# Residual rows weighed in place during the expert stage, in a fused attention and mixture-of-experts layer

### What does this kernel compute?

```python
x = layernorm(x + attention(x))            # 16 blocks of 512 rows, 128 features
# feed-forward part, over all 8192 rows
residual = x
a = layernorm(residual) * nw + nb
combine, dispatch = top1_gate(a, wg, capacity=1024)          # 8 experts
h = gelu(einsum('ecm,emi->eci', dispatch(a), inter_w) + inter_b)
moe = combine(einsum('eci,eim->ecm', h, output_w) + output_b)
res = gelu(a @ res_inter_w + res_inter_b) @ res_output_w + res_output_b
coef = softmax(a @ res_coef)                                 # two numbers a row
out = layernorm(x + (res * coef[:, :1] + moe * coef[:, 1:] + residual))
```

### Which lines change?

The first three blocks' rows are multiplied by their coefficient in `rows` itself, by twelve operations of ScalarE in the expert stage (tiles 1 to 12, between the third and the fourth gelu), where they were written to `y0` at the beginning of the last stage. ScalarE waits at the start of the expert stage until all coefficients are there and all rows have been scattered. The buffers of the last stage are laid out in another order and without the pad; VectorE waits for the end of the experts' first products before it writes `y1`.

```diff
                 act.wait_ge(moe_zeroed, 64)
+                act.wait_ge(s_ready, NB)
+                for k in range(2):
+                    act.wait_ge(scattered[k], 16 * J * NB // 2)
                 in_high(0, 0)
...
+                def weigh_kept(b, j):
+                    act.activation(rows[:, b, j, 0:D], rows[:, b, j, 0:D], ACT.Copy, scale=coef_all[:, b, j, 3:4])\
+                        .then_inc(y0_ready, 1)
...
                     if real(t):
                         gelu(t, e, k, 2)
+                        if 0 < t <= EARLY * J:
+                            weigh_kept((t - 1) // J, (t - 1) % J)
                         gelu(t, e, k, 3)
...
-                act.wait_ge(s_ready, NB)
-                for b in range(EARLY):
-                    weigh(b, b % 2)
                 res_high(act, EARLY + 2, EARLY % 2)
...
                     for j in range(J):
+                        kept = rows[:, b, j, 0:D] if b < EARLY else y0[:, b % 2, j]
                         ve.scalar_tensor_tensor(y1[:, k, j], r[:, j * D:(j + 1) * D], coef_all[:, b, j, 0:1],
-                                                y0[:, b % 2, j], ALU.mult, ALU.add).then_inc(y1_ready, 1)
+                                                kept, ALU.mult, ALU.add).then_inc(y1_ready, 1)
...
+                ve.wait_ge(in_done, IC * NT)
                 for b in range(EARLY):
                     first(b, b)
...
-            place.enter_context(nc.sbuf_tensor("pad", [P, 6144], F32))
-            moe = place.enter_context(nc.sbuf_tensor("moe", [P, 4, J, D], F32))
-            y0 = place.enter_context(nc.sbuf_tensor("y0", [P, 2, J, D], F32))
             y1 = place.enter_context(nc.sbuf_tensor("y1", [P, 4, J, D], F32))
             y2 = place.enter_context(nc.sbuf_tensor("y2", [P, 2, J, D], F32))
             res = place.enter_context(nc.sbuf_tensor("res", [P, 2, J, D], F32))
+            moe = place.enter_context(nc.sbuf_tensor("moe", [P, 4, J, D], F32))
+            y0 = place.enter_context(nc.sbuf_tensor("y0", [P, 2, J, D], F32))
```

More of the change, by code:

```diff
@@ L135, in build @@
         y1_ready = sem("y1_ready")
+        y0_ready = sem("y0_ready")
+        in_done = sem("in_done")
         def wait(eng, s, n):
@@ L957, in experts @@
             sL_ready = sem("sL_ready")
-            in_done = sem("in_done")
             h_ready = sem("h_ready")
@@ L1191, in residual @@
             moe_loaded = [sem(f"moe_loaded{i}") for i in range(4)]
-            y0_ready = sem("y0_ready")
             y2_ready = sem("y2_ready")
```

### What does the profiler show before the change?

How to read it: one execution, slowest core, us unless ns; L and a number is a source line. 1 busy time by engine, 2 the same in 40 slices (tenths; PEclk the granted TensorE clock), 3 DMA queues, 4 the chain that set the end, 5 groups by cost and what they waited for, 6 DMA issues and landing times. The chain is left out here.

```text
span 416.4 us, 8065 instructions
## 1 busy us (share of the span) xinstructions
PE 394.7 (95%) x2284; PEld 316.5 (76%) x2284; DVE 331.7 (80%) x1158; ACT 309.4 (74%) x634; POOL 281.3 (68%) x291
## 2 busy tenths in 40 slices
PE   8899999999999999987989999999999899999990
PEld 7567777767667777755888888888877689999990
DVE  4657898888888888876428999999996378898985
ACT  3878777787877777878748787887877887777760
POOL 4245677888888878775450466666757729999992
PEclk9999999999999999999899999999999999999996
DMA  8671244441121111400023232432211033334312
GB/s 242 245 259 52 78 172 172 178 166 67 43 63 56 33 34 32 133 6 8 7 81 105 86 108 53 132 115 86 65 39 45 14 127 101 103 106 142 110 52 76
DMA packets 27087, 39.49 MB, mean 95 GB/s; under 512 B 4718, under 2 KB 10861, under 8 KB 27042
## 3 DMA queue, kind: packets, MB, share of 16 engines
q1 hardware_dynamic: 22656, 34.71, 25.3%
q0 software_dynamic: 4096, 4.08, 3.4%
q10 hardware_dynamic: 290, 0.18, 0.2%
HBM read 22.16 MB, written 21.23 MB: 104 GB/s over the span
## 5 line engine op out<-in xcount | busy, mean ns | idle before, releaser
L1117 POOL DMA_INDIRECT moe_dram<-e_out,s_in x64 | 66.9, 1045 | 51.8 <-ACT e_out L1065 35.8
L236 POOL DMA_INDIRECT slots_dram<-rows,slot_all x64 | 63.3, 989 | 37.1 <-DVE slot_all L707 22.6
L180 PEld LDWEIGHTS bank<-res_out,h 128*128 128x128 f32 x480 | 61.6, 191 | 6.2 <-ACT bank L208 1.5
L180 PE MATMUL bank<-res_out,h 128*128 128x128 f32 x480 | 62.5, 275 | 1.1 <-ACT bank L208 1.1
L408 PE MATMUL bank<-probT,x_in 128*128 128x512 f32 x128 | 57.8, 593 | 0.8 <-issue 0.8
L561 ACT ACTIVATE prob<-bank,nmax 128x512 f32<-128x512 f32 x64 | 43.3, 686 | 19.9 <-DVE nmax L668 19.9
L169 ACT ACTIVATE h<-bank,vecs 128x512 f32<-128x512 f32 x64 | 43.1, 683 | 19.0 <-PE bank L164 18.8
L1054 ACT ACTIVATE h<-bank,vecs 128x512 f32<-128x512 f32 x64 | 43.9, 690 | 14.0 <-PE bank L1004 10.4
L1274 POOL TENSOR_SCALAR res<-y,mean,rs 128x128 f32<-128x128 f32 x56 | 48.1, 869 | 2.4 <-issue 2.0
L1158 DVE TENSOR_TENSOR hL<-h,hH 128x512 fp32r<-128x512 f32 x64 | 45.9, 717 | 2.2
L587 ACT ACTIVATE probT<-bank 128x512 f32<-128x512 f32 x64 | 35.9, 594 | 11.1 <-PE bank L448 10.8
(11 more groups left out here) (162 smaller groups left out, 1019.5 us busy)
## 6 DMA issues: line engine op xcount, KB each, us to landing
slots_dram<-empty_t SPq DMA_DIRECT2D x4, 1056.0 KB, 7.2
s_in<-slots_dram SPq DMA_DIRECT2D x16, 264.0 KB, 2.7
xt_in<-x_T SPq DMA_DIRECT2D x16, 256.0 KB, 3.4
x_in<-x_tok SPq DMA_DIRECT2D x16, 256.0 KB, 2.7
moe_dram<-zero_t SPq DMA_DIRECT2D x4, 1024.0 KB
moe<-moe_dram SPq DMA_DIRECT2D x16, 256.0 KB, 2.8
out<-res SPq DMA_DIRECT2D x14, 256.0 KB, 2.0
wi_in<-inter_w SPq DMA_DIRECT2D x8, 256.0 KB, 3.1
```

The costliest lines, as they stand in the source:

```text
L180: mm = pe.matmul(R, h2[:, u, c, j * P:(j + 1) * P], res_out[:, c], start=False, stop=(c == IC - 1), skip_group_check=True)
L236: po.indirect_dma_start(out=slots_dram, out_offset=bass.IndirectOffsetOnAxis(ap=slot_all[:, b, j:j + 1], axis=0), in_=rows[:, b, j], in_of ...
L1117: po.indirect_dma_start(out=moe_dram, out_offset=bass.IndirectOffsetOnAxis(ap=s_in[:, t % RING, j, D:D + 1].bitcast(U32), axis=0), in_=e_o ...
```

### How fast was the old version?

| what | value |
|---|---|
| time, median of 3 runs | 418.33 us |
| time of the profiled execution | 418.19 us |
| its span in the profile | 416.4 us |
| TensorE matmul busy over the span | 394.7 us (95%) |
| VectorE, ScalarE, GpSimd busy over the span | 331.7, 309.4, 281.3 us |
| window 206 to 318 us: TensorE, VectorE, ScalarE, GpSimd busy | 110.43, 99.59, 86.00, 62.83 of 112 us |
| window 330 to 350 us: the same | 18.90, 14.02, 16.64, 11.47 of 20 us |
| window 390 to 405 us: the same | 15.00, 13.11, 10.57, 14.50 of 15 us |

### What was predicted before the run?

TensorE was taken to bound the kernel where the change acts, with GpSimd last to be ready at the end; about 0.3 us plus perhaps 0.1 of GpSimd's gaps gave 418.33 - 0.4 = 417.9 us, range 416.8 to 419.0.

### What happened to the run time?

About level: a run takes 0.28% less time than it did.

| what | before | after |
|---|---|---|
| median over 20 runs each | 418.36 us | 417.31 us |
| ratio after to before | | 0.9972, 95% interval 0.9961 to 0.9982 |
| time of the profiled execution | 418.19 us | 415.98 us |
| its span in the profile | 416.4 us | 414.2 us |
| window 330 to 350 us: TensorE busy | 18.90 of 20 us | 20.00 of 20 us |

The change makes the kernel faster by 1.17 us of 418.36 (0.28%; by the interval 0.75 to 1.63 us). The runs of each kernel fall into two groups, a shorter one with the higher mean granted clock (where it is on record) and a longer one; the medians are 417.09 and 418.46 us before, 415.99 and 417.56 after (419.80, 423.44 and 422.21 us left out), so like against like the gain is 1.10 and 0.90 us.

The account below looks back on a forecast made before the run.

Parts of the forecast that it names:

- The operations fit into the expert stage: Expert stage: one ScalarE operation of about 0.32 us per tile fits the 0.68 us gap before the fourth gelu.
- The new waits at the beginning of the expert stage are hidden: Before the first weights: about 1 us of new waits disappears in ScalarE's 2.38 us idle before the first transpose.
- TensorE gains about 1.1 us in the last stage: Last stage: with 3.83 us off ScalarE, TensorE's 1.10 us wait for a bias vanishes and it runs about 1.1 us earlier.
- GpSimd limits what reaches the end: End of the last stage: GpSimd becomes the last to be ready, so little of TensorE's 1.1 us reaches the end.
- GpSimd's start does not move: Last stage: GpSimd's start hangs on the expert rows coming back from memory, which the change doesn't move.
- GpSimd's own gain is "perhaps 0.1": Last stage: GpSimd normalises without a real pause from 341, so its small gaps give perhaps 0.1 us.
- 0.3 us of slack at its end: Before VectorE's last block: GpSimd's norm of block 13 ended at 405.77, VectorE began at 406.05, so about 0.3 us is gained.
- The rival that would have made the kernel slower: Expert stage: weighing delays a needed gelu 0.3 us in twelve tiles, about 421.9 us; slower by over 0.5% had chance 0.08.

### Why the prediction had the mechanism and not the size

**The main cause.** The kernel became faster by 1.17 us (0.75 to 1.63) because twelve ScalarE operations, 3.83 us in one row, no longer stand at the beginning of the last stage, where rounded inputs, gelus and biases were wanted from the same engine. The weighing in place alone, with the buffers where they were, took 416.76 us (ratio 0.9969); the new places of the buffers alone took 418.28 us (0.9993); and with twelve operations of the same size, whose results nobody reads, put back on ScalarE at that place of the changed kernel the time was 418.08 us (1.0010). The new layout does nothing for the time by itself.

**The operations fit into the expert stage: right.** The prediction said that a single operation of about 0.32 us, the twelfth part of a row of twelve, fits into the 0.68 us that ScalarE waited before each fourth gelu. With the operation in front of it the fourth gelu still waited 0.40 us, so the gap lost 0.28 us: the share in the row was the right size, a little high. (Over all gelus of the stage ScalarE's idle time fell from 14.0 to 10.6 us, which is 0.28 us for each of the twelve operations.) The operation alone lasts 0.40 us, but it starts at 263.42, 0.11 us before the third gelu has ended. On this the Trainium skill, page "ScalarE: Activation LUTs", section "What ACT_TABLE_LOAD costs", says that a `[128, N]` activation costs a fixed part plus 0.833 ns an element, and that activations back to back overlap by some 93 ns. The trace agrees on the overlap with its 0.11 us.

**The new waits at the beginning of the expert stage are hidden: right.** They held ScalarE 0.76 us, where about 1 us was forecast, and its idle time before the first tile went from 2.38 to 1.51 us.

**TensorE gains about 1.1 us in the last stage: right, somewhat low.** Its wait of 1.10 us for a bias is gone, and it finishes 1.49 us earlier, counted from ScalarE's bias of the last expert tile.

**GpSimd limits what reaches the end: right.** In the changed kernel VectorE waits 0.36 us for GpSimd before the last block, where it waited for nothing before; and 1.57 us more work on GpSimd in the middle of the stage brought the changed kernel back to 418.31 us, about 1.0 us of it reaching the end. So of TensorE's 1.49 us only 0.92 reached that point in the traces.

**GpSimd's start does not move: true on balance, and that was luck.** The prediction said that GpSimd's start hangs on the expert rows coming back from memory, which the change doesn't move. Its first square root, with which its first norm begins, did come 16.55 us after the bias of the last expert tile before and 16.56 after. But the last scatter of those rows ended 0.69 us later, and from there the square root followed 0.68 us sooner. With the weighing in place and the buffers where they were the scatters were not late, and the start came at 15.77 us. Why the rows are back sooner after the last scatter (6.61 to 6.88 us in the three traces without the backlog on ScalarE, 7.43 to 7.84 in the three with it) is open.

**GpSimd's own gain is "perhaps 0.1": this step failed.** The prediction took GpSimd's chain as fixed, called it without a real pause, and added 0.3 us of slack at its end to 0.1 us of small gaps: 0.4 us. The slack was sized well (0.25 us were gained there). But the chain from the first square root to the last norm on GpSimd became 0.68 us shorter, not 0.1. Most of that stood in the trace of before: ScalarE's late input made VectorE wait 1.36 us at 346.11, the variance came late at 350.37, and GpSimd stood idle 0.46 us before its third square root at 350.62. That idle time is gone, and two square roots are 0.09 us shorter each. GpSimd's idle time was read as a share of the stretch (14.5 of 15 us at the end), not followed to what ended each gap at the beginning of the stage; the same backlog that held TensorE held GpSimd too. With 0.68 in place of 0.1 the sum is 0.25 + 0.68 = 0.93 us, 417.4 us, against 417.31 measured.

**The forecast of 417.9 us, range 416.8 to 419.0, mostly within 0.5%.** The time lies in the range, 0.28% below before, and the gain is nearly three times the 0.4 us that were forecast. The rival that would have made the kernel slower, a weighing that delays a gelu in twelve tiles, did not come: TensorE was busy 110.30 of the 112 us from 206 to 318, where it had been 110.43.

**What the other half of the change costs, and what stays open.** The trace gives 0.92 us for the change, the runs at like clock 0.90 and 1.10. With the weighing in place but the buffers where they were, so that VectorE writes its first `y1` later, the runs give 1.32 and 1.17 us and the trace 1.38. So the new layout with VectorE's earlier start was no gain and seems to take 0.1 to 0.4 us away. How much is open: at the lower clock 7 runs of 416.73 to 417.08 us stand against 11 of 417.20 to 417.77, but they were taken at different times, between which the kernel before differed by 0.23 us; at the higher clock the two gains are only 0.07 us apart.

### What carries over to other kernels?

When work leaves an engine that two others wait for, follow each of them to the end separately: the one that looks full may have a gap that has the same cause, and then its limit moves as well. A stretch's busy share does not show that; the list of what ended each idle time does, read at the beginning of the stage where the backlog is. And price a moved operation by how much the wait behind it shrinks (here 0.28 us), not by its own duration (0.40 us), part of which lies under the operation ahead of it.

### What did the runs show of the hardware?

Most of GpSimd's scatters to the experts' rows take 0.97 us. In the traces before and after, those that start 0.09 us or more into a VectorE subtraction of one SBUF tensor from another took 1.32 or 1.44 us, and those that start when a VectorE cast of an SBUF tensor has still 0.25 us or more to run 1.09 to 1.24; scatters that start at most 0.04 us into a subtraction kept about 0.97. VectorE's earlier start in the changed kernel moved such a subtraction, at 325.01, onto a scatter. The 0.35 us that this scatter lost put the last one, which would have started at 330.33, behind the start of the next subtraction at 330.58. The timeline after:

```profile
325.01 0.69 DVE L157 TENSOR_TENSOR xL<-kept_T,xH 128x512 fp32r<-128x512 f32 x1 [0.38 <-ACT xH L152]
...
325.23 1.32 POOL L1127 DMA_INDIRECT moe_dram<-e_out,s_in  x1 [0.30 <-issue]
...
326.85 0.97 POOL L1127 DMA_INDIRECT moe_dram<-e_out,s_in  x1 [0.31 <-issue]
...
330.58 0.69 DVE L157 TENSOR_TENSOR xL<-kept_T,xH 128x512 fp32r<-128x512 f32 x1 [4.88 <-ACT xH L152]
...
330.68 1.44 POOL L1127 DMA_INDIRECT moe_dram<-e_out,s_in  x1 [0.30 <-issue]
```

In the kernel with the weighing in place and the old layout the first of these subtractions begins after the scatter did, and the scatter keeps its 0.97 us:

```profile
326.45 0.97 POOL L1127 DMA_INDIRECT moe_dram<-e_out,s_in  x1 [0.30 <-issue]
...
326.78 0.68 DVE L158 TENSOR_TENSOR xL<-kept_T,xH 128x512 fp32r<-128x512 f32 x1
```

The Trainium skill, page "SBUF — State Buffer", section "SBUF: two separate sides", describes a port pair that VectorE and GpSimd share: a VectorE operation with two SBUF inputs and a GpSimd operation that reads SBUF shut each other out, and the first to start keeps the pair. The trace agrees with who waits: the scatter at 325.23 was 0.35 us longer than 0.97 when 0.47 us of the subtraction were still to run, and the scatter at 326.45 that had started first lost nothing. It differs for the scatters that start at most 0.04 us into a subtraction: they lost nothing either, though the subtraction is recorded as the first. In the trace of the kernel with the old layout the last scatter ended 8.89 us after the bias of the last expert tile and GpSimd's first square root came 15.77 us after it, in the trace of the change 9.69 and 16.56: the two longer scatters account for the 0.79 us. That is one trace of each.

The granted clock of TensorE at the end of the attention stage was 0.73 on average from 195 to 200 us in the trace of before (0.50 from 198 to 200) and 1.00 in the trace of the change, after idle times of 1.69 and 1.70 us on the same instructions. Of the six traces of this case, all with this idle time of 1.69 or 1.70 us, the clock fell from the upper to the lower of its two levels (1.2 and 2.4 GHz) in three and stayed in three. From the end of the idle time to the bias of the last expert tile it took 127.80 to 128.19 us where it fell and 126.61 to 126.64 where it did not: 1.2 to 1.6 us, as much as the change itself.
